# Edge stage of a graph network: the two message products that share a PSUM bank move apart in TensorE's turn, and half of each group's products move to the next turn

### Which function is being tuned?

```python
def _L0_gnn_ref(n_embed, e_embed, senders, receivers, W0, b0, W1, b1, W2, b2, Wg):
    h = jnp.concatenate([n_embed[senders], n_embed[receivers]], axis=-1)
    h = jnp.tanh(h @ W0 + b0)          # 512 -> 416
    h = jnp.tanh(h @ W1 + b1)          # 416 -> 324
    h = h @ W2 + b2                    # 324 -> 256
    h = h * (e_embed @ Wg)             # 128 -> 256
    return _segment_mean(h, senders, n_embed.shape[0])
...
edge_index = jnp.stack([src, dst])
x = _layernorm(x + _L0_gnn_ref(x, edge_attr_128, src, dst, ...), axis=-1)
x = _layernorm(x + _L1_gnn_ref(x, edge_index, ...), axis=-1)
x = _layernorm(x + _L2_gnn_ref(x, edge_index, ...), axis=-1)
x = _layernorm(x + _L3_gnn_ref(x, edge_index, ...), axis=-1)
```

### Which lines change?

TensorE's turn takes `second` 2 and 3 of the group before last after its first two transposes, then `first` 0 and 1 together and transposes 2 and 3 together; it keeps `second` 0 and 1 of the last group and `first` 2 in the second half. The bank of `first` now alternates with the group's parity. ScalarE's and VectorE's turns follow the same order, GpSimd's is as it was; the three loops run one turn more at the end. Two loads of table words into registers in the stage behind the edges, on VectorE (34 blocks of steps) and ScalarE (25 rows of tiles), no longer skip the check of their bounds at run time. The diff:

```diff
@@ -586,6 +573,10 @@
                 def has(self, k):
                     return not isinstance(self.it, int) or 0 <= self.group(k) < G
 
+            def lag(c):
+
+                return -1 if c < GC // 2 else -2
+
             def edge_loop(eng, body, first, head, tail, last):
 
                 for i in range(first, head):
@@ -687,23 +678,24 @@
                         return
                     if m == 0:
                         pe.wait_ge(s_lo1, (j + 1) * GC)
-                    wait(pe, s_lo2, H2T * j + m - 1 if m == 2 else H2T * j)
+                    wait(pe, s_lo2, H2T * j + m - 1)
                     cols = slice(m * H2P, (m + 1) * H2P)
                     for k in range(H1F):
-                        split_product(bH[m % 2][0:H2P, :], (w1h[:, k, cols], w1l[:, k, cols]),
+                        split_product(bH[(z + m) % 2][0:H2P, :], (w1h[:, k, cols], w1l[:, k, cols]),
                                       (hidden1h[:, z, k], hidden1l[:, z, k]), k == 0, False)
-                    pe.matmul(bH[m % 2][0:H2P, :], w1h[0:H1Q, H1F, cols].bitcast(F32R),
+                    pe.matmul(bH[(z + m) % 2][0:H2P, :], w1h[0:H1Q, H1F, cols].bitcast(F32R),
                               hidden1h[0:H1Q, z, H1F].bitcast(F32R), start=False, stop=True).then_inc(s_L1, 1)
 
                 def second(t, c):
 
-                    j, z = t.group(-1), t.slot(-1)
-                    if not t.has(-1):
+                    back = lag(c)
+                    j, z = t.group(back), t.slot(back)
+                    if not t.has(back):
                         return
                     if c == 0:
                         pe.wait_ge(s_th2, H2T * (j + 1))
                         pe.wait_ge(s_lo2, H2T * (j + 1))
-                        pe.wait_ge(s_eT[z], 16 * (t.use(-1) + 1))
+                        pe.wait_ge(s_eT[z], 16 * (t.use(back) + 1))
                     wait(pe, s_msg, j * GC + c - 1)
                     e = slice(c * C, (c + 1) * C)
                     for k in range(H2T):
@@ -741,19 +733,19 @@
                 def body(t):
                     transposes(t, 0)
                     transposes(t, 1)
+                    places_before(t)
+                    second(t, 2)
+                    second(t, 3)
                     first(t, 0)
-                    places_before(t)
+                    first(t, 1)
                     transposes(t, 2)
-                    first(t, 1)
                     transposes(t, 3)
                     second(t, 0)
                     second(t, 1)
                     first(t, 2)
-                    second(t, 2)
-                    second(t, 3)
                     places_after(t)
 
-                edge_loop(pe, body, -1, 3, G - 1, G + 1)
+                edge_loop(pe, body, -1, 3, G - 1, G + 2)
 
             @blk.scalar
             def _(act):
@@ -782,7 +774,7 @@
                     if m == 0:
                         wait(act, s_L2, (j - 1) * GC)
                     act.wait_ge(s_L1, H2T * j + m + 1)
-                    src = bH[m % 2][0:rows, :]
+                    src = bH[(z + m) % 2][0:rows, :]
                     act.activation(hidden2h[0:rows, z, m].bitcast(F32R), src, ACT.Tanh,
                                    bias=b1c[0:rows, m:m + 1]).then_inc(s_hi2, 1)
                     act.wait_ge(s_hi2, H2T * j + m + 1)
@@ -790,8 +782,8 @@
 
                 def gate_out(t, c):
 
-                    j = t.group(-1)
-                    if not t.has(-1):
+                    j = t.group(lag(c))
+                    if not t.has(lag(c)):
                         return
                     act.wait_ge(s_L2, j * GC + c + 1)
                     wait(act, s_msg, (j - 1) * GC + c + 1)
@@ -800,17 +792,17 @@
                 def body(t):
                     first_tanh(t, 0)
                     first_tanh(t, 1)
+                    gate_out(t, 2)
+                    gate_out(t, 3)
                     second_tanh(t, 0)
+                    second_tanh(t, 1)
                     first_tanh(t, 2)
-                    second_tanh(t, 1)
                     first_tanh(t, 3)
                     gate_out(t, 0)
                     gate_out(t, 1)
                     second_tanh(t, 2)
-                    gate_out(t, 2)
-                    gate_out(t, 3)
-
-                edge_loop(act, body, -1, 3, G - 1, G + 1)
+
+                edge_loop(act, body, -1, 3, G - 1, G + 2)
 
             @blk.vector
             def _(v):
@@ -864,7 +856,7 @@
                     v.wait_ge(s_th2, H2T * j + m + 1)
                     if m == 0:
                         wait(v, s_L2, (j - 1) * GC)
-                    v.tensor_tensor(hidden2l[0:rows_m, z, m].bitcast(F32R), bH[m % 2][0:rows_m, :],
+                    v.tensor_tensor(hidden2l[0:rows_m, z, m].bitcast(F32R), bH[(z + m) % 2][0:rows_m, :],
                                     hidden2h[0:rows_m, z, m], ALU.subtract).then_inc(s_lo2, 1)
 
                 def one_hots(t):
@@ -899,31 +891,31 @@
 
                 def message(t, c):
 
-                    j, z = t.group(-1), t.slot(-1)
-                    if not t.has(-1):
+                    j, z = t.group(lag(c)), t.slot(lag(c))
+                    if not t.has(lag(c)):
                         return
                     v.wait_ge(s_gt, j * GC + c + 1)
                     v.tensor_tensor(rows_out[:, z, c, 0:D], bO[c % 2][:, 0:D], gate[:, c],
                                     ALU.mult).then_inc(s_msg, 1)
 
                 def body(t):
-                    one_hots(t)
                     first_low(t, 0)
                     first_low(t, 1)
+                    message(t, 2)
+                    message(t, 3)
+                    places(t)
                     add(t, 0)
                     second_low(t, 0)
-                    places(t)
+                    one_hots(t)
+                    second_low(t, 1)
+                    add(t, 1)
                     first_low(t, 2)
-                    add(t, 1)
-                    second_low(t, 1)
                     first_low(t, 3)
-                    add(t, 2)
                     message(t, 0)
                     message(t, 1)
+                    add(t, 2)
                     add(t, 3)
                     second_low(t, 2)
-                    message(t, 2)
-                    message(t, 3)
 
                 for z in range(2):
                     table_rows(z, z)
@@ -931,7 +923,7 @@
                 v.memset(hidden2l[:], 0.0).then_inc(s_one, 1)
                 v.tensor_copy(count_to, iota[:, 0:P]).then_inc(s_one, 1)
                 v.wait_ge(s_one, 3)
-                edge_loop(v, body, -2, 3, G - 5, G + 1)
+                edge_loop(v, body, -2, 3, G - 5, G + 2)
                 v.wait_ge(s_next, G)
                 v.tensor_copy(degree[:], bD[:, 0:T])
 
@@ -1094,7 +1086,7 @@
                 def body(it, first):
                     _, words = nc.values_load_multi_w_load_instructions(
                         turn_words[0:1, bass.ds(it * (LOADS // 4), LOADS // 4)], engines=[v.engine], min_val=0,
-                        max_val=64 * BK, skip_runtime_bounds_check_because="turns before a step and up to three more")
+                        max_val=64 * BK)
                     for u in range(LOADS):
                         v.wait_ge(s_row[u % RS], 16 * (it * (LOADS // RS) + (u // RS + 1)))
                         wait(v, s_step, it * LOADS + (u - HOTS + 1) if not (first and u < HOTS) else 0)
@@ -1257,7 +1249,7 @@
 
                     _, end = nc.values_load_multi_w_load_instructions(
                         ends[0:1, bass.ds(a, 1), 0:B].rearrange("p a b -> p (a b)"), engines=[act.engine],
-                        min_val=1, max_val=NST, skip_runtime_bounds_check_because="the table is built between 1 and NST")
+                        min_val=1, max_val=NST)
                     for b in range(B):
                         k = a * B + b
                         w = (z + b) % 2
```

### What did one profiled run look like?

One profiled execution on the slowest core, in us unless ns is written; L12 is line 12 of the kernel. 1 busy time (PEld: TensorE's weight loads), 2 busy tenths in 40 slices (PEclk: granted clock), 3 DMA queues, 4 the chain that ended last, 5 costly groups with the idle time before them and its releaser, 6 DMA issues. The chain is left out here.

```text
span 3707.1 us, 68629 instructions
## 1 busy us (share of the span) xinstructions
PE 3298.7 (89%) x19277; PEld 2783.2 (75%) x19278; DVE 2156.1 (58%) x5404; ACT 1576.1 (43%) x3210; POOL 1363.5 (37%) x1410
## 2 busy tenths in 40 slices
PE   7688888888888888888888889899999999999999
PEld 6466766777767666767676766777888999999888
DVE  7566666666666665666666668899444211124422
ACT  2344545554555444555454547777111111111244
POOL 2556666666666555666665422222000000000000
PEclk9799999999999999999999989999999999999999
DMA  4444444444444433444444368888755666666465
GB/s 159 138 124 129 129 129 130 136 132 126 134 133 134 124 119 118 129 132 132 135 125 120 97 190 254 253 263 264 228 176 176 205 210 211 205 218 203 144 206 163
DMA packets 288343, 605.46 MB, mean 163 GB/s; under 512 B 38577, under 2 KB 195850, under 8 KB 288266
## 3 DMA queue, kind: packets, MB, share of 16 engines
q1 hardware_dynamic: 170848, 321.14, 28.0%
q0 software_dynamic: 73216, 232.67, 20.7%
q10 hardware_dynamic: 44202, 50.63, 4.0%
HBM read 493.97 MB, written 110.32 MB: 163 GB/s over the span
## 5 line engine op out<-in xcount | busy, mean ns | idle before, releaser
L998 PE MATMUL bank<-ring,parts 128*128 128x320 f32 x4000 | 641.6, 316 | 5.4 <-issue 2.5
L998 PEld LDWEIGHTS bank<-ring,parts 128*128 128x128 f32 x4000 | 595.1, 188 | 16.3 <-issue 10.9
L679 PE MATMUL bank<-w2h,hidden2h 108*128 108x256 f32 x1248 | 421.0, 337 | 143.1 <-DVE rows_out L906 112.0
L624 POOL DMA_INDIRECT msgs<-rows_out,sidx x416 | 427.5, 1028 | 306.9 <-PE bank L712 157.4
L617 POOL DMA_INDIRECT p_in<-p_tab,gidx x416 | 402.1, 967 | 289.2 <-issue 125.6
L617 POOL DMA_INDIRECT q_in<-q_tab,gidx x416 | 408.7, 982 | 231.3 <-issue 116.1
L679 PE MATMUL bank<-hidden1h,w1h 128*108 128x512 f32 x936 | 422.1, 451 | 23.7 <-DVE hidden2l L867 22.0
L679 PEld LDWEIGHTS bank<-w2h,hidden2h 108*128 108x128 f32 x1248 | 248.6, 199 | 194.0 <-DVE rows_out L906 142.4
L680 PE MATMUL bank<-hidden1l,w1h 128*108 128x512 f32 x936 | 382.6, 409 | 0.1
L681 PE MATMUL bank<-hidden1h,w1l 128*108 128x512 f32 x936 | 380.0, 406 | 0.0
L681 PE MATMUL bank<-w2h,hidden2l 108*128 108x256 f32 x1248 | 366.1, 293 | 4.2 <-issue 4.1
(11 more groups left out here) (243 smaller groups left out, 6137.6 us busy)
## 6 DMA issues: line engine op xcount, KB each, us to landing
ring<-counts SPq DMA_DIRECT2D x250, 800.0 KB, 4.3
R_buf<-msgs SPq DMA_DIRECT2D x544, 130.0 KB, 3.0
counts<-cells ACTq DMA_DIRECT2D x125, 320.0 KB, 3.4
eT<-in_edge_T SPq DMA_DIRECT2D x104, 256.0 KB
p_in<-p_tab,gidx POOLq DMA_INDIRECT x416
q_in<-q_tab,gidx POOLq DMA_INDIRECT x416
msgs<-rows_out,sidx POOLq DMA_INDIRECT x416
p_tab<-p_out SPq DMA_DIRECT2D x25, 208.0 KB, 1.9
```

The costliest lines, as they stand in the source:

```text
L624: pool.indirect_dma_start(out=msgs[:], in_=rows_out[:, z, c], in_offset=None, out_offset=bass.IndirectOffsetOnAxis(ap=sidx[:, z, c:c + 1], ...
L679: pe.matmul(out, lh.bitcast(F32R), rh.bitcast(F32R), start=first, stop=False)
L998: mm = pe.matmul(banks[q][:, 0:NW], part[:, TB * i + a, h * P:(h + 1) * P].bitcast(dt), ring[:, slot, a].bitcast(dt), start=first and x == ...
```

### How fast was the old version?

| | us |
|---|---|
| median of 3 timed runs | 3271.97 |
| lowest, highest | 3269.51, 3274.46 |
| profiled execution: span, the one time that its page has | 3707.1 |
| TensorE matmul busy | 3298.7 (89%) |
| VectorE busy | 2156.1 (58%) |
| ScalarE busy | 1576.1 (43%) |
| GpSimd busy | 1363.5 (37%) |
| mean granted TensorE clock | 0.959 |

### What happened to the run time?

Run time went up by 3.0%.

The kernel after takes 3371.3 us against 3272.9 us: ratio 1.0302, 95% interval 1.0287 to 1.0317. It is slower by 98 us where 75 us less was forecast.

What follows compares the result with a forecast made beforehand. The prediction took TensorE as the fullest engine in the edge stage (422 of 500 us), losing time to bank and operand waits. From 3272 us it took 85 us regained and added 10 us of costs: 3197 us, between 3115 and 3265.

Steps and rivals of the forecast that it cites:

- The prize of 213 us of bank waits: Edge stage: TensorE waits 213 us for banks and operands, 2 us in each of 104 turns; wider spacing removes nearly all bank waits.
- Discounting the waits to 40%: Edge stage: 40% of the 213 us of TensorE waits taken as what a timed run gets back, 85 us.
- the 435 us: The recording lengthens the run by 435 us, and makes part of the bank waits read from it.
- GpSimd at 15.2 us a turn: Edge stage: 12 indirect DMAs at 0.97 plus 0.30 us fill 15.2 of 17.6 us, capping the gain at about 2.4 us a turn.
- The way to the other side: Edge stage: late scatters hold VectorE's places step, losing 0.5 us a turn, 52 us; 3334 us with additions; chance of slower 0.10.
- 6 us for the checks: Stage behind the edges: bounds checks, which no row prices, allowed 6 us as a guess.
- No added arithmetic: Edge stage: the change adds no arithmetic and only puts steps of one bank further apart.
- one extra turn: Edge stage: one extra, mostly empty turn costs about 4 us.

### Why was the prediction wrong?

The main cause of the measured outcome is in two places. The two run-time checks of bounds, in the stage behind the edges, cost 55 us: with them alone the kernel took 3328.0 us instead of 3272.9 us. The new order of the edge stage costs 35 us: with it alone the kernel took 3307.4 us, because GpSimd's 12 indirect DMAs a turn became the limit at 15.67 us, where they and TensorE had both stood at 15.3 us. Together that is 90 of 98 us. In the one recording of the full change the first q gather (of the rows of the second table) took 1.47 us instead of the 1.41 us that it takes with the new order alone, which would make some 6 us of the rest; why was not tried.

- **The prize of 213 us of bank waits, of which 85 us were to come back in a timed run.** This step failed first, and it set the sign. The waits were read from a recording that lasted 3707 us where the timed runs last 3272 us. In a recording of the old order that lasted 3270 us TensorE is busy in 500.00 of 500 us in the edge stage, and its matmuls have none of those waits. There was nothing to take: with one gather a turn left out, so that GpSimd does not limit, the old order took 3268.9 us and the new one 3268.1 us. Discounting the waits to 40% for the long recording was a guess with no row behind it; the number to respect was the 435 us, twice the whole sum of those waits.
- **GpSimd at 15.2 us a turn, taken as a cap of the gain at 2.4 us a turn.** The figure was nearly right (15.32 us measured), but the 17.6 us that it was set against came from the long recording. TensorE's own turn is 15.25 us, so there was no room above GpSimd, and the cap was worked out as if its time were fixed. Here anything that lengthens one DMA shows in full. The new order placed an add of VectorE just ahead of the first q gather, which went from 0.95 to 1.41 us: the turn went from 15.32 to 15.67 us, and 104 turns make 37 us. With one gather left out of the new order the loss was gone.
- **The way to the other side, VectorE held by the landing of the scatters.** The wait came, 3.0 us a turn, more than the 0.5 us priced. But it was not the cost: with one step of VectorE moved, which cut it from 292 to 103 us, the kernel took 3326.2 us, 19 us more. GpSimd, which sets the turn of the new order, never waited for VectorE. The order of VectorE's steps mattered by where its adds fall: after that move the first q gather was down to 1.07 us, but the last scatter took 1.49 instead of 0.97 us.
- **6 us for the checks.** A guess with no row; this term of the sum measured 55 us, and it is the larger half of the loss. Each word costs VectorE's sequencer 0.2 us, which is 1.65 us in each of 17 blocks of 32 steps or 28 us, and ScalarE runs 125 checks of its own. In that stage TensorE waits on VectorE, and VectorE on ScalarE: TensorE was idle for 34 us more. It was also busy for 21.5 us more with the same matmuls, since its mean granted clock in the stage fell from 1.00 to 0.95; the clock was at its lower level (0.50) for 51 us, in twelve stretches behind the blocks' checks. How much each engine's checks cost was not tried.
- **No added arithmetic and one extra turn.** The matmul count is the same in both, 19277. The 4 us for the extra turn did not show: with one gather left out, the new order, which has that turn, took 3268.1 us and the old one 3268.9 us.

The Trainium skill says in SBUF — State Buffer, section "Who interferes with whom", that a VectorE instruction with two inputs in SBUF contends with a GpSimd instruction that reads SBUF, and that the one that issues first makes the other wait. The traces agree for the long DMA: VectorE's adds of the gathered rows have both inputs in SBUF, and the long gather of the new order started 0.22 us behind one in the turn read, the long scatter of the order with the moved step 0.08 us. The same section says, as an inference, that this form of instruction should leave the making of DMA descriptors alone; here a DMA issue behind such an add took 0.46 us more, so the measurement decides. That a port is what is held was not shown; that the end of the DMA goes with the add was.

### What carries over to other kernels?

Compare the span of a recording with the timed runs before reading its waits: where it is longer by more than the waits are worth, they cannot be priced from it, and a second recording comes first. When two engines are each within a few per cent of a turn's length, count both floors, one by its instructions and one by its issues, and test which binds by leaving work out of one. Look through a diff for side changes in other stages, such as run-time checks on register loads: here the largest part of the loss was in two lines that had nothing to do with the change's purpose.

### What did the hardware show that was not expected?

- The issue of one indirect DMA on GpSimd takes 0.95 to 1.0 us plus 0.30 us, and 1.2 to 1.5 us when an add of VectorE with both inputs in SBUF started 0.1 to 0.2 us before it (1.38 to 1.47 us in the new order, 1.20 to 1.27 us for five of the old one). Not each overlap costs: in the same turns other gathers ran beside such adds in 0.95 us, among them those that started 0.4 to 0.5 us behind one. Which moment of the issue is sensitive stays open.
- A run-time check of bounds on one register word took 183 + 23 ns on VectorE's sequencer. With eight of them ahead of each of 17 blocks, TensorE's mean granted clock in the stage was 0.95 instead of 1.00.
- The register operations to cut a word to 10 bits were free within 0.1% (0.9996).
